# Causal scores of a linear-attention kernel: telling even and odd heads apart on the keys instead of the queries

## The chip, the cores and the metric

The kernel runs on one core of one Trainium2 chip. The metric is the device time of one execution in microseconds (us); the median of three runs is given. Durations of instructions come from one further execution that was profiled.

## The reference, cut to what matters

The input is 8 sequences of 1024 tokens with 256 channels. The first layer is linear attention with 16 heads of 16 channels, the second a feed-forward network whose weights are weighted sums of low-rank factors. Around each stands a residual and a layer norm. The change touches only the attention:

```python
q = jax.nn.elu(apply_rope(q) * SCALE) + 1.0      # (B, N, 16 heads, 16)
k = jax.nn.elu(apply_rope(k) * SCALE) + 1.0
# scan over the tokens of a sequence, for each head:
kv = kv + outer(k_t, v_t);  ks = ks + k_t
out_t = (q_t @ kv) / maximum(q_t . ks, 1e-6)
```

## The kernel before, in words

**Stages.** The attention stage walks over 64 tiles of 128 tokens and ends at about 450 us. Then the two weight matrices of the feed-forward network are composed (to about 545 us), and then the network itself runs. The change touches the attention stage only.

**A tile.** A scan over 128 tokens is done in two halves of 64. For each half, the output is the query times the state at the half's start (`from_state`, L971), plus masked scores times values (`from_scores`, L983). The scores are products of a key and a query within one head, 16 channels deep. Two heads (a pair, 32 channels) share one row group of 32 partitions of TensorE. To keep the two heads of a pair apart, ScalarE copies the transposed queries out of PSUM twice: once multiplied by a column that is 1 for even heads and 0 for odd ones (L489), once by its opposite (L490). Both copies lie in `qT_heads`. The keys are copied once and whole (L495). `scores` (L958) then issues, for 2 blocks of 128 channels, 2 halves of tokens, 2 kinds of head and 4 row groups, one product of a 32x64 block of keys (stationary) and a 32x64 block of masked queries (moving): 32 products. Even heads land on PSUM partitions 0 to 63, odd ones on 64 to 127. In float32 each product is two weight loads and two matmuls, so 64 of each in a tile. `from_state` needs the unmasked queries: GpSimd adds the two copies again into `qT` (`sum_q`, L367, its addition on L373).

**Order.** Every engine has its instructions written out by hand in a function `step(t)`, and they meet by semaphores. A step works on several tiles at once: rotary products for tile t+3, features for t+2, running sum of keys for t+1, transposes, state and scores for t, output for t-1, projection of the output and residual for t-2.

- TensorE (L993): in every eighth step no `add_keys`; `running_sum` (L945), `project_qk` (L894, six 512-column matmuls on L890), transpose of q, `project_v`, transpose of k (L939), `output_projection` (six on L890), wait for `qT_summed`, `from_state` (L979), wait for `v_used`, half the state update (L932), `from_scores` (L989), the other half (L932), wait for `kT_ready` and `qT_ready`, `scores` (L967).
- ScalarE (L497): `split_x` (L425), `features` (relu L459, exp L462), `spread_v` (L444, twice), `move_q` (L489, L490), `move_v` (L432, twice), `move_k` (L495), `split_k` (L452), `move_y` (L480), `move_o` (L471, L472).
- GpSimd (L389): `split_o` (L381), `split_x` (L358), `sum_q` (L373), `split_k` (L364), `rope_sum` (L353), `add_y` (L387).
- VectorE (L741): mask of the carried state (L660), `mask_scores` (L703), `normalise_q` (L716, L718, L720, L723), `finish_features` (L654), rotary cosine (L633), mask of the middle state (L660), rotary sine (L633), statistics (L698).

The relu of tile n on ScalarE waits for `rope_sum` of n on GpSimd (L455). GpSimd's `split_k` waits for ScalarE's `split_k` of the same tile (L363) and stands ahead of `rope_sum` in its queue.

Of the kernel before, what the change touches and what calls it, by code (L numbers as in the profile page):

```python
# [8 lines left out]
ALU = mybir.AluOpType  # L9
ACT = mybir.ActivationFunctionType  # L10
AX = mybir.AxisListType

P = 128
BATCH, SEQ, DIM = 8, 1024, 256
HEADS, HD = 16, 16
HALF = 64
TILES = BATCH * SEQ // P
TILES_PER_SEQ = SEQ // P
KT = DIM // P
# [29 lines left out]
def build_program(nc, xT, x, w_qkv, w_out, consts, tri, rope_table, logits, factors, out):  # L49
    with ExitStack() as ctx:  # L50
        def sb(name, shape, dt=F32):
            return ctx.enter_context(nc.sbuf_tensor(name, shape, dt))

        def sem(name):
            return ctx.enter_context(nc.semaphore(name))
# [10 lines left out]
        def const(name):  # L66
            return const_sb[:, cols[name][0]:cols[name][1]]
# [36 lines left out]
        q_norm = sb("q_norm", [P, 2, DIM])  # L104
        qT = sb("qT", [P, 2, KT, P])

        qT_heads = sb("qT_heads", [P, KT, 2, P])

        tri_raw = qT_heads[:].rearrange("p k a n -> p (k a n)")[:, 0:2 * P]
        kT = sb("kT", [P, KT, P])  # L110

        state_sb = sb("state_sb", [P, 2, 2, KT, PAIR])
        scores_sb = sb("scores_sb", [P, 4, 4, HALF])
# [59 lines left out]
        b_scores = psum[:, 4:8, :]  # L173
        b_v, b_kT, b_qT = bank[4][:, 0:DIM], bank[6][:, 0:DIM], bank[7][:, 0:DIM]

        def flat(a):
# [10 lines left out]
        (topk_step, topk_done, top_exp_done, top_w_done, bcast_ready, factor_w_ready, zeroed, w_high, w_low) = (  # L187
            sem(n) for n in ("topk_step", "topk_done", "top_exp_done", "top_w_done", "bcast_ready",
                             "factor_w_ready", "zeroed", "w_high", "w_low"))
        (qT_summed, k_high, k_low, x_high, x_low, qk_ready, v_ready, qk_used, v_used, v_spread, v_swapped, acc_zeroed, ksum_zeroed,  # L190
         roped_ready, exp_done, relu_done, feat_ready, carry_ready, ksum_ready, ksum_used, den_done,
         den_inv_done, qnorm_ready,
         state_ready, mid_ready, kT_psum, qT_psum, kT_ready, qT_ready, scores_ready,
         scores_masked, o_ready, o_high, o_used, o_low, y_ready, y_used, y_added, stats1_ready) = (sem(n) for n in (
             "qT_summed", "k_high", "k_low", "x_high", "x_low", "qk_ready", "v_ready", "qk_used", "v_used",
             "v_spread", "v_swapped", "acc_zeroed", "ksum_zeroed", "roped_ready", "exp_done", "relu_done", "feat_ready", "carry_ready", "ksum_ready",
             "ksum_used", "den_done", "den_inv_done",
             "qnorm_ready", "state_ready", "mid_ready", "kT_psum", "qT_psum",
# [19 lines left out]
        def has(t, shift):  # L218
            return 0 <= t + shift < TILES

        def loads_of(n):

            return n // 2 + 1

        def at(n, least):
            return n >= least
# [118 lines left out]
        @block.gpsimd  # L345
        def _(pool):
            def rope_sum(n):

                pool.wait_ge(qk_used, n + 1)
                if at(n, 1):  # L350

                    pool.wait_ge(feat_ready, n)
                nc.gpsimd.tensor_tensor(roped, rope_cos, rope_sin, ALU.add).then_inc(roped_ready, 1)  # L353

            def split_x(n, ring):

                pool.wait_ge(x_high, n + 1)
                nc.gpsimd.tensor_tensor(xT_low[:, ring], xT_in[:, ring % 2], xT_high[:, ring].bitcast(F32),  # L358
                                        ALU.subtract).then_inc(x_low, 1)

            def split_k(n, slot):

                pool.wait_ge(k_high, n + 1)  # L363
                nc.gpsimd.tensor_tensor(k_hl[:, slot % 2, 1], feat_k(slot), k_hl[:, slot % 2, 0].bitcast(F32),  # L364
                                        ALU.subtract).then_inc(k_low, 1)

            def sum_q(n, p):  # L367

                pool.wait_ge(qT_ready, 2 * n + 2)
                if at(n, 2):  # L370

                    pool.wait_ge(o_ready, n - 1)
                nc.gpsimd.tensor_tensor(qT[:, p], qT_heads[:, :, 0, :], qT_heads[:, :, 1, :], ALU.add).then_inc(qT_summed, 1)  # L373

            def split_o(n):

                pool.wait_ge(o_used, n + 1)
                if at(n, 1):

                    pool.wait_ge(y_ready, n)  # L380
                nc.gpsimd.tensor_tensor(oT_low, oT[:], oT_high.bitcast(F32), ALU.subtract).then_inc(o_low, 1)  # L381

            def add_y(n, p, loads):
                pool.wait_ge(s_res[p], 16 * loads)
                pool.wait_ge(y_used, n + 1)
                row = stream[:, n, :]
                nc.gpsimd.tensor_tensor(row, y_sb[:], row, ALU.add).then_inc(y_added, 1)  # L387

            def step(t):  # L389
                if has(t, -2):  # L390
                    split_o(t - 2)
                if has(t, 4):
                    split_x(t + 4, (t + 4) % XRING)
                if has(t, 0):
                    sum_q(t, t % 2)
                if has(t, 2):
                    split_k(t + 2, (t + 2) % KRING)
                if has(t, 3):
                    rope_sum(t + 3)
                if has(t, -2):  # L400
                    add_y(t - 2, t % 2, loads_of(t - 2))

            nc.gpsimd.memset(v_pairs[:], 0.0).then_inc(zeroed, 1)
            nc.gpsimd.memset(v_parts[:], 0.0).then_inc(zeroed, 1)
            nc.gpsimd.memset(exponent[:], -0.5).then_inc(zeroed, 1)
            split_x(0, 0)
            tile_steps(step)

            pool.wait_ge(var1_ready, 1)
            pool.wait_ge(zeroed, 3)  # L410
            nc.gpsimd.tensor_tensor(rstd1[:], var1[:], exponent[:], ALU.pow).then_inc(rstd1_ready, 1)
            with pool.Fori(0, GROUPS) as g:

                pool.wait_ge(var2_ready, g + 1)
                nc.gpsimd.tensor_tensor(rstd2[:], var2[:], exponent[:, 0:GROUP], ALU.pow).then_inc(rstd2_ready, 1)  # L415
# [3 lines left out]
        def _(act):  # L419
            copy = nc.scalar.activation  # L420
# [58 lines left out]
                    act.wait_ge(y_added, n)  # L479
                copy(y_sb[:], y_bank(n), ACT.Copy).then_inc(y_used, 1)  # L480

            def move_q(n):

                act.wait_ge(qT_psum, n + 1)
                q = b_qT.rearrange("p (k n) -> p k n", k=KT)
                if at(n, 1):

                    act.wait_ge(qT_summed, n)
                copy(qT_heads[:, :, 0, :], q, ACT.Copy, scale=const("even")).then_inc(qT_ready, 1)  # L489
                copy(qT_heads[:, :, 1, :], q, ACT.Copy, scale=const("odd")).then_inc(qT_ready, 1)  # L490

            def move_k(n):

                act.wait_ge(kT_psum, n + 1)
                copy(kT[:], b_kT.rearrange("p (k n) -> p k n", k=KT), ACT.Copy).then_inc(kT_ready, 1)  # L495

            def step(t):  # L497
                if has(t, 4):
                    split_x(t + 4, (t + 4) % XRING, loads_of(t + 4))
                if has(t, 2):  # L500
                    features(t + 2)
                if has(t, -1):
                    spread_v(t - 1, (t - 1) % 2)
                if has(t, 0):
                    move_q(t)
                    move_v(t, t % 2)
                    move_k(t)
                if has(t, 2):
                    split_k(t + 2, (t + 2) % KRING)
                if has(t, -2):  # L510
                    move_y(t - 2)
                if has(t, -1):
                    move_o(t - 1)
# [369 lines left out]
        def _(pe):  # L883
            mm = nc.tensor.matmul
# [70 lines left out]
                pe.wait_ge(feat_ready, n + 1)  # L955
                transpose(b_kT, feat_k(slot)).then_inc(kT_psum, 1)

            def scores(t):  # L958

                for k in range(KT):  # L960
                    for half in range(2):
                        span = slice(half * HALF, (half + 1) * HALF)
                        column = (2 * k + half) * HALF
                        for odd in range(2):
                            for r in range(4):
                                rows = slice(32 * r, 32 * r + 32)
                                last = mm(b_scores[odd * HALF:(odd + 1) * HALF, r, column:column + HALF],  # L967
                                          kT[rows, k, span], qT_heads[rows, k, odd, span], start=True, stop=True)
                last.then_inc(scores_ready, 1)

            def from_state(o, parity, first):  # L971
# [21 lines left out]
            def step(t):  # L993
                parity = t % 2
# [23 lines left out]
                if has(t, -1):  # L1018

                    pe.wait_ge(s_const, 16)  # L1020
                    pe.wait_ge(qT_summed, t)
                    if at(t, 2):

                        pe.wait_ge(o_used, t - 1)
                    from_state(o_bank(t - 1), 1 - parity, t % TILES_PER_SEQ == 1)
# [14 lines left out]
                if has(t, 0):  # L1040

                    pe.wait_ge(mid_ready, t + 1)
                    add_to_state(1, parity, t % KRING)

                    pe.wait_ge(kT_ready, t + 1)
                    pe.wait_ge(qT_ready, 2 * t + 2)
                    scores(t)


            pe.wait_ge(w_high, KT)  # L1050
# [6 lines left out]
            for fc in range(2):  # L1057
                for half in range(2):
                    last = mm(b_o[half * RANK:(half + 1) * RANK, fc * PAIRS:(fc + 1) * PAIRS],
                              tri_raw[0:2, RANK:2 * RANK], top_w[:, fc, half:TOPK:2], start=True, stop=True)  # L1060
# [148 lines left out]
```

## Time and profile before

| | |
|---|---|
| median of three runs | 923.8 us (923.46, 923.8, 930.28) |
| profiled execution, its own time | 921.68 us |
| its span, first to last instruction | 919.9 us |
| mean granted TensorE clock | 0.991 of 2.4 GHz |
| PE (TensorE matmul) busy | 869.9 us, 95%, 14144 instructions |
| PEld (weight load) busy | 746.7 us, 81%, 14144 instructions |
| DVE (VectorE) busy | 679.2 us, 74% |
| ACT (ScalarE) busy | 560.0 us, 61% |
| POOL (GpSimd) busy | 340.6 us, 37% |

Shares are over the whole span. Matmuls are pipelined, and the profile counts an engine busy from the first start to the last end, so a busy PE can still be paced by something else. "L12" is line 12 of the kernel; SPq is the queue of transfers. An idle time in square brackets stands before the instruction of its row, with what ended it; "issue" is idle time for which the profile shows nothing that was waited for.

### The profile page before, as it was taken

Reading aid. Unit: us, or ns where it says so; the run is one execution under the profiler, and the core shown is the slowest. Engines: PE = TensorE matmul, PEld = TensorE weight load, DVE = VectorE, ACT = ScalarE, POOL = GpSimd, SP = SyncE. Lnnn points to the kernel's source line nnn. Section 1 sums busy time; section 2 is a strip of 40 time slices with the busy share of each in tenths; the row PEclk is TensorE's granted clock in tenths of the full one; section 3 lists DMA queues with packets and bytes.
Section 4 is the critical chain, followed back from the end, with each engine's and each line's share of the span. In section 5 each row is a group of like instructions: output and inputs, shape, how many; then the busy total and the mean of one; then the engine's idle time right before and its main releaser. Section 6 shows DMA issues by size and latency. Waiting matters only on the chain.

```text
span 919.9 us, 35195 instructions
## 1 busy us (share of the span) xinstructions
PE 869.9 (95%) x14144; PEld 746.7 (81%) x14144; DVE 679.2 (74%) x1520; ACT 560.0 (61%) x1294; POOL 340.6 (37%) x408
## 2 busy tenths in 40 slices
PE   3799999999998999999799999999999999999996
PEld 2688888888887888888677997888888888888885
DVE  5688888888887888787566656777777777777764
ACT  3688888888887888787655553444444444444441
POOL 3477777777777777766240000000000000000000
PEclk9899999999999999999999999999999999999998
DMA  5422222222221222211289842222222222222221
GB/s 174 107 67 63 70 61 67 60 68 61 68 72 56 60 68 64 64 56 27 72 217 229 220 101 70 69 68 68 68 68 68 68 68 70 69 69 70 70 53 34
DMA packets 110951, 74.14 MB, mean 81 GB/s; under 512 B 71012, under 2 KB 104420, under 8 KB 110820
## 3 DMA queue, kind: packets, MB, share of 16 engines
q1 hardware_dynamic: 110820, 72.24, 29.6%
q8 instruction: 100, 1.64, 0.7%
q14 instruction: 31, 0.25, 0.1%
HBM read 39.18 MB, written 8.39 MB: 52 GB/s over the span
## 4 chain that ended last, share of the span: by engine, by line
issue 56%; PE 19%; ACT 10%; POOL 10%; DMA 2%; SPq 1%; DVE 1%; POOLq 0%; ACTq 0%; DVEq 0%
PE psum L890 8%; POOL scratch L353 5%; PE psum L967 3%; ACT v_pairs L444 3%; POOL qT L373 3%; POOL w_hl L364 2%; ACT scratch L459 2%; PE psum L945 2%; ACT qT_heads L489 2%; ACT qT_heads L490 2%; PE psum L932 2%; PE psum L989 2%; PE psum L979 1%; PE psum L939 1%; ACT v_parts L432 1%
## 5 line engine op out<-in xcount | busy, mean ns | idle before, releaser
L890 PE MATMUL psum<-wqkv_hl,w_hl 128*128 128x512 f32 (+1 forms) x1536 | 348.5, 375 | 12.9 <-DVE wqkv_hl L621 9.1
L890 PEld LDWEIGHTS psum<-wqkv_hl,w_hl 128*128 128x128 f32 x1536 | 264.1, 191 | 61.1 <-issue 11.5
L1147 PE MATMUL psum<-w_hl,split_store 128*128 128x512 f32 x512 | 181.7, 399 | 0.0
L415 POOL TENSOR_TENSOR rstd<-var,exponent 128x4 f32<-128x4 f32 x16 | 16.1, 1008 | 428.5 <-DVE var L692 428.5
L588 ACT ACTIVATE split_store<-psum 128x512 fp32r<-128x512 f32 x128 | 76.8, 600 | 140.8 <-PE psum L890 140.7
L1149 PE MATMUL psum<-w_hl,split_store 128*128 128x256 f32 x512 | 143.8, 281 | 0.0
L855 DVE TENSOR_TENSOR split_store<-scratch,split_store 128x512 fp32r<-128x512 f32 x128 | 85.8, 685 | 46.1 <-ACT scratch L592 46.0
L1147 PEld LDWEIGHTS psum<-w_hl,split_store 128*128 128x128 f32 x512 | 96.3, 188 | 24.0
L703 DVE TENSOR_TENSOR scores_sb<-psum,const_sb 128x1024 f32<-128x1024 f32 x64 | 78.3, 1224 | 31.8 <-PE psum L967 31.8
L1080 PE MATMUL psum<-split_store 128*128 128x256 f32 (+1 forms) x576 | 92.9, 322 | 5.3 <-DVE split_store L738 5.3
L1149 PEld LDWEIGHTS psum<-w_hl,split_store 128*128 128x128 f32 x512 | 96.8, 189 | 0.8
L1080 PEld LDWEIGHTS psum<-split_store 128*128 128x128 f32 x576 | 81.3, 190 | 16.0 <-DVE split_store L738 9.0
L633 DVE TENSOR_TENSOR scratch<-psum,rope_tab 128x512 f32<-128x512 f32 x128 | 86.9, 681 | 4.9 <-PE psum L890 4.9
L353 POOL TENSOR_TENSOR scratch<-scratch 128x512 f32<-128x512 f32 x64 | 82.2, 1285 | 9.7 <-DVE scratch L633 9.3
L592 ACT ACTIVATE scratch<-psum 128x512 f32<-128x512 f32 x128 | 76.3, 596 | 3.8 <-DVE split_store L855 3.8
L459 ACT ACTIVATE scratch<-scratch 128x512 f32<-128x512 f32 x64 | 40.5, 633 | 60.9 <-POOL scratch L353 60.9
L373 POOL TENSOR_TENSOR qT<-qT_heads 128x256 f32<-128x256 f32 x64 | 49.8, 778 | 72.3 <-ACT qT_heads L490 72.3
L967 PE MATMUL psum<-qT_heads,kT 32*64 32x64 f32 x4096 | 64.1, 232 | 10.3 <-issue 10.0
L967 PEld LDWEIGHTS psum<-qT_heads,kT 32*64 32x64 f32 x4096 | 52.7, 131 | 15.5 <-issue 12.7
L862 DVE TENSOR_TENSOR stream<-psum,stream 128x256 f32 (+1 forms) x64 | 27.2, 424 | 49.9 <-PE psum L1149 48.1
L364 POOL TENSOR_TENSOR w_hl<-feat,w_hl 128x256 fp32r<-128x256 f32 x64 | 46.9, 732 | 40.1 <-ACT w_hl L452 40.1
L890 PE MATMUL psum<-wout_hl,split_store 128*128 128x256 f32 x384 | 60.9, 294 | 0.0
(100 smaller groups left out, 1463.4 us busy)
## 6 DMA issues: line engine op xcount, KB each, us to landing
slot<-factors SPq DMA_DIRECT2D x64, 320.0 KB, 4.3
xT_in<-xT SPq DMA_DIRECT2D x64, 128.0 KB, 2.9
stream<-x SPq DMA_DIRECT2D x64, 128.0 KB, 2.9
v_parts<-v_parts SPq DMA_DIRECT2D x128, 64.0 KB, 2.0
scratch<-stream SPq DMA_DIRECT2D x16, 512.0 KB, 3.0
out<-stream SPq DMA_DIRECT2D x16, 512.0 KB, 2.9
v_parts<-feat SPq DMA_DIRECT2D x240, 32.0 KB, 1.9
slot<-w_qkv SPq DMA_DIRECT2D x2, 384.0 KB, 3.9
```

Of the source, the lines that this page charges most:

```text
L353: nc.gpsimd.tensor_tensor(roped, rope_cos, rope_sin, ALU.add).then_inc(roped_ready, 1)
L373: nc.gpsimd.tensor_tensor(qT[:, p], qT_heads[:, :, 0, :], qT_heads[:, :, 1, :], ALU.add).then_inc(qT_summed, 1)
L588: copy(hT_hl[:, 0, f, :], bank[f % RING], ACT.Gelu_apprx_tanh)
L592: copy(gelu_out[:, f % 2], bank[f % RING], ACT.Gelu_apprx_tanh).then_inc(h_act, 1)
L633: return nc.vector.tensor_tensor(to, qk[:, :, ::-1, :] if sine else qk, table, ALU.mult)
L703: nc.vector.tensor_tensor(scores_sb[:], b_scores[:, :, 0:4 * HALF].rearrange("p r (h q) -> p r h q", h=4), const("score_mask").unsqueeze(1 ...
L855: nc.vector.tensor_tensor(hT_hl[:, 1, f, :], gelu_out[:, f % 2], hT_hl[:, 0, f, :].bitcast(F32), ALU.subtract).then_inc(h_low, 1)
L890: product = mm(to, left[a], right[b], start=start and first and i == 0, stop=(last and i == 2) or not start, skip_group_check=not start)
L967: last = mm(b_scores[odd * HALF:(odd + 1) * HALF, r, column:column + HALF], kT[rows, k, span], qT_heads[rows, k, odd, span], start=True, s ...
L1080: last = mm(to, part[a][:, left], part[b][:, right], start=start and i == 0, stop=True, skip_group_check=True)
L1147: mm(to.rearrange("p (a n) -> p a n", a=2), high, w2_hl[:, :, f, :], start=(f == 0), stop=True, skip_group_check=True)
L1149: last = mm(to[:, DIM:2 * DIM], low, w2_hl[:, 0, f, :], start=False, stop=True, skip_group_check=True)
```

## The change

The masked copies are made of the keys: `kT_heads` holds, for each block of channels and each half of 64 tokens, the even heads' keys and then the odd heads' keys, 128 columns side by side. They become one stationary block of 32x128 for each row group, and the unmasked queries are streamed once: 16 products instead of 32. ScalarE copies the queries once, unmasked, straight into `qT`, so `sum_q` and the semaphore `qT_summed` go. The results land where they did.

```diff
-        qT_heads = sb("qT_heads", [P, KT, 2, P])
-        kT = sb("kT", [P, KT, P])
+        kT_heads = sb("kT_heads", [P, KT, 2, 2, HALF])
...
-            def sum_q(n, p):
-                pool.wait_ge(qT_ready, 2 * n + 2)
-                if at(n, 2):
-                    pool.wait_ge(o_ready, n - 1)
-                nc.gpsimd.tensor_tensor(qT[:, p], qT_heads[:, :, 0, :], qT_heads[:, :, 1, :], ALU.add).then_inc(qT_summed, 1)
...
-                if has(t, 0):
-                    sum_q(t, t % 2)
...
-            def move_q(n):
+            def move_q(n, p):
                 act.wait_ge(qT_psum, n + 1)
-                q = b_qT.rearrange("p (k n) -> p k n", k=KT)
-                if at(n, 1):
-                    act.wait_ge(qT_summed, n)
-                copy(qT_heads[:, :, 0, :], q, ACT.Copy, scale=const("even")).then_inc(qT_ready, 1)
-                copy(qT_heads[:, :, 1, :], q, ACT.Copy, scale=const("odd")).then_inc(qT_ready, 1)
+                if at(n, 2):
+                    act.wait_ge(o_ready, n - 1)
+                copy(qT[:, p], b_qT.rearrange("p (k n) -> p k n", k=KT), ACT.Copy).then_inc(qT_ready, 1)
             def move_k(n):
                 act.wait_ge(kT_psum, n + 1)
-                copy(kT[:], b_kT.rearrange("p (k n) -> p k n", k=KT), ACT.Copy).then_inc(kT_ready, 1)
+                if at(n, 1):
+                    act.wait_ge(scores_ready, n)
+                k = b_kT.rearrange("p (k h n) -> p k h n", k=KT, h=2)
+                copy(kT_heads[:, :, :, 0, :], k, ACT.Copy, scale=const("even"))
+                copy(kT_heads[:, :, :, 1, :], k, ACT.Copy, scale=const("odd")).then_inc(kT_ready, 1)
...
-                        for odd in range(2):
-                            for r in range(4):
-                                rows = slice(32 * r, 32 * r + 32)
-                                last = mm(b_scores[odd * HALF:(odd + 1) * HALF, r, column:column + HALF],
-                                          kT[rows, k, span], qT_heads[rows, k, odd, span], start=True, stop=True)
+                        for r in range(4):
+                            rows = slice(32 * r, 32 * r + 32)
+                            last = mm(b_scores[:, r, column:column + HALF],
+                                      kT_heads[rows, k, half].rearrange("p a n -> p (a n)"),
+                                      qT[rows, parity, k, half * HALF:(half + 1) * HALF], start=True, stop=True)
...
-                    pe.wait_ge(qT_summed, t)
...
-                    pe.wait_ge(qT_ready, 2 * t + 2)
-                    scores(t)
+                    pe.wait_ge(qT_ready, t + 1)
+                    scores(parity)
```

## Rows read from the trace of the kernel before

**Rows 1.** Windows: busy us (x instructions) of each engine, granted clock, DMA share, GB/s

```profile
200.00:300.00 100.00, 96.14 (x2780) 84.85 (x2779) 82.73 (x169) 81.71 (x214) 73.36 (x92) 1.00 0.23 63
```

**Rows 2.** Source line L967, the scores: ns min/median/max, first and last start; idle before

```profile
L967 PEld LDWEIGHTS psum<-qT_heads,kT x4096: 127/131/227, 33.4 to 446.2; 32*64 32x64 f32 x196
L967 PE MATMUL psum<-qT_heads,kT x4096: 211/217/363, 33.4 to 446.3; 32*64 32x64 f32 x196
...
  issue: 22.7, 30
```

**Rows 3.** Timeline of PE, an undisturbed tile: start us, us, engine line, instructions merged

```profile
273.77 0.91 PE L967 MATMUL psum<-qT_heads,kT 32*64 32x64 f32 x64
274.62 0.74 PE L945 MATMUL psum<-w_hl 128*128 128x256 f32 x4
...
278.54 0.65 PE L979 MATMUL psum<-qT,state_sb 32*32 32x64 f32 x32
...
279.26 0.63 PE L989 MATMUL psum<-scores_sb,v_pairs 128*32 128x64 f32 x32
279.80 0.33 PE L932 MATMUL psum<-v_parts,feat 128*32 128x32 f32 x16
280.06 0.30 PE L967 MATMUL psum<-qT_heads,kT 32*64 32x64 f32 x6
```

**Rows 4.** Timeline of all engines, 53.0 to 59.6 us

```profile
53.00 0.73 POOL L364 TENSOR_TENSOR w_hl<-feat,w_hl 128x256 fp32r<-128x256 f32 x1 [0.63 <-ACT w_hl L452]
...
53.21 0.91 PE L967 MATMUL psum<-qT_heads,kT 32*64 32x64 f32 x64
...
53.70 1.28 POOL L353 TENSOR_TENSOR scratch<-scratch 128x512 f32<-128x512 f32 x1
...
55.01 0.63 ACT L459 ACTIVATE scratch<-scratch 128x512 f32<-128x512 f32 x1 [0.88 <-POOL scratch L353]
...
57.07 0.47 ACT L489 ACTIVATE qT_heads<-psum,const_sb 128x256 f32<-128x256 f32 x1
...
57.44 0.47 ACT L490 ACTIVATE qT_heads<-psum,const_sb 128x256 f32<-128x256 f32 x1
57.80 0.76 ACT L432 ACTIVATE v_parts<-psum 64x256 f32<-64x256 f32 x2
...
58.58 0.38 ACT L495 ACTIVATE kT<-psum 128x256 f32<-128x256 f32 x1
...
58.86 0.41 ACT L452 ACTIVATE w_hl<-feat 128x256 fp32r<-128x256 f32 x1
...
59.34 0.73 POOL L364 TENSOR_TENSOR w_hl<-feat,w_hl 128x256 fp32r<-128x256 f32 x1 [0.63 <-ACT w_hl L452]
...
59.55 0.31 PE L967 MATMUL psum<-qT_heads,kT 32*64 32x64 f32 x8
```

**Rows 5.** Timeline of PE, the scores of a tile with a long gap

```profile
293.89 0.86 PE L967 MATMUL psum<-qT_heads,kT 32*64 32x64 f32 x58
296.25 0.34 PE L967 MATMUL psum<-qT_heads,kT 32*64 32x64 f32 x6 [1.49 <-issue]
```

**Rows 6.** DMA queue of instructions: packets, MB, share of 16 engines

```profile
q8 instruction: 100, 1.64, 0.7%
```

**Rows 7.** Timelines of stretches cut short, L945 and L967: what starts in them

```profile
235.78 0.30 PEld L945 LDWEIGHTS psum<-w_hl 128*128 128x128 f32 x2
...
235.78 0.54 PEld L945 LDWEIGHTS psum<-w_hl 128*128 128x128 f32 x4
...
234.94 0.32 PE L967 MATMUL psum<-qT_heads,kT 32*64 32x64 f32 x9
```

**Rows 8.** Groups by line and form, 60 to 440 us: busy us, mean ns, idle before, releaser

```profile
L945 PEld LDWEIGHTS psum<-w_hl 128*128 128x128 f32 x218 | 29.4, 188 | 3.9
...
L939 PEld LDWEIGHTS psum<-const_sb,feat 128*128 128x128 f32 x116 | 13.8, 141 | 0.0
```

**Rows 9.** Who waited for whom on GpSimd, 60 to 440 us: us, times, longest

```profile
POOL qT L373 <- ACT qT_heads L490: 62.0, 58, 2.5
```

More of the change, by code:

```diff
@@ L105, in build_program @@
         qT = sb("qT", [P, 2, KT, P])
-        qT_heads = sb("qT_heads", [P, KT, 2, P])
-        tri_raw = qT_heads[:].rearrange("p k a n -> p (k a n)")[:, 0:2 * P]
-        kT = sb("kT", [P, KT, P])
+        kT_heads = sb("kT_heads", [P, KT, 2, 2, HALF])
+        tri_raw = kT_heads[:].rearrange("p k h a n -> p (k h a n)")[:, 0:2 * P]
         state_sb = sb("state_sb", [P, 2, 2, KT, PAIR])
@@ L189, in build_program @@
                              "factor_w_ready", "zeroed", "w_high", "w_low"))
-        (qT_summed, k_high, k_low, x_high, x_low, qk_ready, v_ready, qk_used, v_used, v_spread, v_swapped, acc_zeroed, ksum_zeroed,
+        (k_high, k_low, x_high, x_low, qk_ready, v_ready, qk_used, v_used, v_spread, v_swapped, acc_zeroed, ksum_zeroed,
          roped_ready, exp_done, relu_done, feat_ready, carry_ready, ksum_ready, ksum_used, den_done,
@@ L194, in build_program @@
          scores_masked, o_ready, o_high, o_used, o_low, y_ready, y_used, y_added, stats1_ready) = (sem(n) for n in (
-             "qT_summed", "k_high", "k_low", "x_high", "x_low", "qk_ready", "v_ready", "qk_used", "v_used",
+             "k_high", "k_low", "x_high", "x_low", "qk_ready", "v_ready", "qk_used", "v_used",
              "v_spread", "v_swapped", "acc_zeroed", "ksum_zeroed", "roped_ready", "exp_done", "relu_done", "feat_ready", "carry_ready", "ksum_ready",
@@ L504, in step @@
                 if has(t, 0):
-                    move_q(t)
+                    move_q(t, t % 2)
                     move_v(t, t % 2)
@@ L956, in transpose_k, with scores @@
                 transpose(b_kT, feat_k(slot)).then_inc(kT_psum, 1)
-            def scores(t):
+            def scores(parity):
                 for k in range(KT):
                     for half in range(2):
-                        span = slice(half * HALF, (half + 1) * HALF)
                         column = (2 * k + half) * HALF
-                        for odd in range(2):
-                            for r in range(4):
-                                rows = slice(32 * r, 32 * r + 32)
-                                last = mm(b_scores[odd * HALF:(odd + 1) * HALF, r, column:column + HALF],
-                                          kT[rows, k, span], qT_heads[rows, k, odd, span], start=True, stop=True)
+                        for r in range(4):
[3 more added lines that the diff above has]
+                                      qT[rows, parity, k, half * HALF:(half + 1) * HALF], start=True, stop=True)
                 last.then_inc(scores_ready, 1)
```

## The prediction

> **What bounds the kernel now.** I read the windows first, to see which engine has no room in the attention stage. Between 200 and 300 us PE's matmuls are busy 96% of the time, weight loads and VectorE some 85% and 83%, ScalarE 82%, GpSimd 73%, at a granted clock of 1.00, so 2.4 GHz [rows 1]. So PE is the first suspect, but busy is not paced. The source line of the scores gives the period: 64 tiles, first start 33.4, last 446.3, hence 412.9/63 = 6.55 us a tile [rows 2]. The same rows name 22.7 us of idle time that ends in "issue", 30 times, loads and matmuls counted separately.
>
> Then the timeline, to see what a tile is made of. In an undisturbed tile PE goes from scores to scores in 280.06 - 273.77 = 6.29 us with no gap [rows 3]. Next, the same timeline for another place, 53.21 to 59.55: here the period is 6.34 us, and it is not PE that sets it [rows 4]. A ring of ScalarE and GpSimd closes in exactly that time: GpSimd's `split_k` (53.00) is followed at 53.70 by `rope_sum`, this releases the relu at 55.01, then come exp, spread, L489, L490, L432, L495 and L452, and the next `split_k` starts at 59.34, after waiting for L452. 59.34 - 53.00 = 6.34, with no slack but the hand-overs. So there are two paces: PE 6.29, ring 6.34. The mean of 6.55 is above both by 0.21 to 0.26 us.
>
> The rest is in gaps: 58 of the 64 matmuls of the scores, then 1.49 us of nothing, then the other 6 [rows 5]. Nothing is waited for. My reading is that the instructions are late: they come in 100 packets of together 1.64 MB, 16.4 KB each [rows 6]. PE's 28,288 loads and matmuls make that some 58 bytes an instruction, or about 280 instructions a packet. A tile has 186 pairs of load and matmul, 160 of them in the dense stretch from `from_state` (278.54) to the end of the scores (280.06 + 0.84, by 53.21 to 54.05, which is 280.90), so 320 instructions in 2.36 us, more than a whole packet. Where a packet ends in there, the next is not there yet.
>
> **The change, part by part.**
>
> *Ring, ScalarE.* L489 and L490 take from 57.07 to 57.80, 0.73 us; L495 takes 58.58 to 58.86, 0.28 us to the next start [rows 4]. After the change the single copy is the unscaled one (0.28) and the pair of scaled ones is that of the keys (0.73). The sum stays 1.01 us. The ring stays at 6.34 us. `v_used` comes 0.45 us earlier in it, and `kT_ready` when it does now: the keys' copies would start at 58.13 and 58.50, and with 0.47 the second ends at 58.97; L495 ended at 58.96. The scores started at 59.55, so 0.58 us of cover is left; beyond it each delay would be PE's. The new waits for `o_ready` and `scores_ready` are for work of an earlier step, done some 3 us before: 0, and behind them would queue all of ScalarE's step.
>
> *Ring, GpSimd.* L373 goes. It waited 62.0 us in 58 tiles for L490 [rows 9], and behind it `split_k` waits another 0.63 us for L452 [rows 4]. So GpSimd gives up work that was beside the ring, and gains only a longer wait at L364: 0 us. What hides it now is that wait. PE's wait for `qT_summed` also goes; `from_state` follows with no gap [rows 3]: 0.
>
> *PE, the scores.* Before, 64 loads of 64 columns and 64 matmuls of 64 columns, eight tiles of the array at a time. The first round of eight shows the price of one: the ninth matmul starts 0.32 - 0.217 = about 0.105 us after the first [rows 7, 2], which is one load and one matmul of 64 columns, about 0.053 each if they cost alike per column. Eight rounds of 0.059 or so would be 0.47, yet the block takes 0.84 us from its start to L945's [rows 3, 4]: the second half is slower, paced by something else than the array, likely the dispatch.
> After, there are 32 pairs, again in eight rounds, now of four row groups. The matmul has 64 columns as before, so 0.053 us. The load has 128 columns, and no row shows one with 32 rows in float32. Bounds from rows: the loads of L945, 128 columns, come 0.30 - 0.189 = 0.11 us after each other at the start, when nothing holds them back, and (0.54 - 0.189)/3 = 0.117 over four [rows 7, 8]. That is the upper price. The lower: the loads of L939, float32 and 128 columns as well, last 0.141 where L945's last 0.188 and the scores' with 64 columns 0.131 [rows 8, 2]; if 0.053 of the 0.131 is the columns' part, 0.078 is fixed, and L939's columns cost 0.063, so a round would be 0.063 to 0.067. I take 0.111, because 64 columns at 0.053 and 128 at 0.11 are one line and L939 is a transpose.
> So if loads run behind matmuls, the block is 8 x 0.111 for the loads, 0.053 for the last matmul, 0.02 for its stagger, and 0.10 until L945 starts (now 0.15 from the last matmul's start to L945, of which 0.053 is that matmul) = 1.06 us. Against 0.84 that is +0.22 us. PE's own period becomes 6.29 + 0.22 = 6.51.
> The Trainium skill, "TensorE: Matmul & The Clock Gate", section on LDWEIGHTS, says that a weight load costs by its columns, not by its rows, and that 32x128 takes as long as 128x128. By that rule the halved number of loads saves nothing; it speaks against the lower price, and the trace agrees for 64 against 128 columns, with 0.053 and 0.11 us.
>
> *PE, the gaps.* The dense stretch becomes 128 pairs, 256 instructions, less than one packet, and takes 2.36 + 0.22 = 2.58 us: 99 instructions a microsecond instead of 136. A tile needs 308 in place of 372. I expect nearly all of the 0.21 to 0.26 us a tile to go, and leave 0.02. Both bounds: 0 and all of it remaining.
>
> *Sum.* One tile in eight has no `add_keys`, 0.24 us less on PE (two of L945's four at 0.12), so it falls back to the ring's 6.34. Mean after: (7 x 6.51 + 6.34)/8 + 0.02 = 6.51. Against 6.55: -0.04 us x 63 = -2.5 us. The profiled execution took 921.68 (span 919.9, 1.8 around it), so it becomes 919.2. The median of the runs is 2.1 above the profiled one, so the forecast is 921.3 us: two effects of some 14 us each that cancel.
>
> **The rivals.**
>
> 1. *Cheap loads.* Loads at L939's price: the block is 8 x 0.067 + 0.17 = 0.71 us, PE's period 6.16, the gaps gone. Then the ring decides: 6.34 in place of 6.55, -0.21 x 63 = -13 us, 910.5 us. For it: the 0.141 of L939. Against it: the 0.11 of L945. Even here the ring takes half of what PE gains.
> 2. *Loads that don't hide (slower).* If a row group's next load waits until its matmul ends, a round is 0.111 + 0.053 + about 0.01 = 0.17, the block 1.36 + 0.11 = 1.47, PE's period 6.92, gaps gone: +0.33 x 63 = +21 us with the eighth tiles taken into account, 944 us. It decides, with a loss of over 1%, as soon as a round costs more than 0.14. Against it: `from_scores`, all rows and 32 columns, runs at (0.63 - 0.22)/31 = 0.013 us a matmul [rows 3], taking 0.22 for one as in [rows 2], 0.053 for four at a time, so nothing but the matmul. For it: those are other shapes of the array, and the scores' shape is new.
> The same page of the Trainium skill says in its section on packing small matmuls that a load overlaps running matmuls only where its row group differs. By that rule this rival would hold; `from_scores` shows a load under the matmuls of the same rows in this kernel, so I give it little.
> 3. *The gaps stay.* If they aren't the instructions' lateness, or move to another place: (7 x 6.51 + 6.34)/8 + 0.2 = 6.69, +0.14 x 63 = +9 us, 933 us. For it: L945 and L890 follow at once. Against it: the gap lies inside a block of one line that waits for nothing [rows 5].
>
> **How the numbers follow.** Forecast 0.50, cheap loads 0.25, loads that don't hide 0.12, gaps that stay 0.13. The range 8 times in 10 goes from 908 (cheap loads, with 2 us for the spread of runs) to 935 (gaps that stay); it leaves out rival 2 and a little below. A measurement of this kernel tells about 1%, 9 us, from no change. Faster by over 1% is rival 1 and a fifth of the forecast's own spread to loads of 0.10 (together 0.31), slower is rival 2 and half of rival 3 (0.19), the rest 0.50 lies within 1%.
>
> **What would show it.** The scores' loads, 32x128, with a mean near 0.184 and 64 columns' matmuls near 0.22; the block L967 to L945 at 1.06 us; PE's period in undisturbed tiles 6.51; "issue" before the scores down from 22.7 us to under 4; some 86 packets of instructions (100 less the 14% of loads and matmuls that go); relu still waiting for GpSimd, but ScalarE with slack; L364's wait longer by what L373 took. A block under 0.8 us with the period at 6.34 means rival 1, one near 1.4 rival 2, gaps of over 1 us at another line rival 3.

## The result and the profile after

| | before | after |
|---|---|---|
| median | 924.55 us (4 runs, 923.46 to 930.28) | 915.84 us (4 runs, 914.79 to 917.01) |
| profiled execution | 921.68 us, span 919.9 | 914.79 us, span 913.0 |
| ratio of the runs | | 0.9885, 95% interval 0.9855 to 0.9915 |

By the ratio of the runs the changed kernel is 1.15% faster; the two medians alone differ by 8.7 us, 0.94%. The forecast was 921.3 us, 0.3% faster; the sign and the range (908 to 935) held, the size was too small.

The source line of the scores is read first, as in [rows 2]. Columns: instructions, ns min/median/max, first and last start.

```profile
L958 PEld LDWEIGHTS psum<-qT,kT_heads x2048: 181/187/188, 32.4 to 438.0; 32*128 32x128 f32 x187
L958 PE MATMUL psum<-qT,kT_heads x2048: 269/270/319, 32.4 to 438.0; 32*128 32x64 f32 x187
its engine sat idle before it (us, times) until:
who waited for it (us, times):
  DVE scores_sb L696: 30.1, 63
```

The period by these rows is (438.0 - 32.4)/63 = 6.44 us, where it was 6.55. (The last start in such a row is that of the last instruction, so both figures hold the length of the last block; from a tile's first product to the next tile's, the means over the stage are 6.42 and 6.54.) The list under "its engine sat idle" is empty: 22.7 us of "issue" are gone, a sum in which a gap counts once for the loads and once for the matmuls. A weight load of 32x128 has a median of 187 ns.

The timeline of PE shows a full tile and, from 238.61, a short one (compare [rows 3]):

```profile
238.61 1.12 PE L958 MATMUL psum<-qT,kT_heads 32*128 32x64 f32 x32
239.66 0.74 PE L938 MATMUL psum<-w_hl 128*128 128x256 f32 x4
...
243.59 0.43 PE L971 MATMUL psum<-qT,state_sb 32*32 32x64 f32 x16
...
244.89 0.45 PE L958 MATMUL psum<-qT,kT_heads 32*128 32x64 f32 x8
...
270.88 1.12 PE L958 MATMUL psum<-qT,kT_heads 32*128 32x64 f32 x32
271.93 0.74 PE L938 MATMUL psum<-w_hl 128*128 128x256 f32 x4
...
275.85 0.65 PE L971 MATMUL psum<-qT,state_sb 32*32 32x64 f32 x32
...
277.38 0.34 PE L958 MATMUL psum<-qT,kT_heads 32*128 32x64 f32 x4
```

The block of scores takes 271.93 - 270.88 = 1.05 us (it was 0.84), the full tile 277.38 - 270.88 = 6.50 us (it was 6.29). The tile from 238.61 takes 6.28: once in a sequence `from_state` does one half only, 16 matmuls in place of 32. Of eight tiles one is short for this reason and one for the lack of `add_keys` (6.26 to 6.27 us).

The queue of instructions, against [rows 6], and who waited for whom between 60 and 430 us, against [rows 9]:

```profile
q8 instruction: 84, 1.38, 0.7%
```

```profile
POOL w_hl L364 <- ACT w_hl L442: 136.9, 57, 3.1
ACT scratch L449 <- POOL scratch L353: 48.8, 57, 1.1
DVE state_sb L653 <- PE psum L925: 28.3, 57, 0.8
DVE scores_sb L696 <- PE psum L958: 26.5, 58, 0.8
```

GpSimd gave up its sum and waits 2.4 us a tile for ScalarE instead. PE has waits of 1 to 2 us in all here. It is busy 368.6 of 370 us in this stretch, and it alone paces the tile.

So two things happened to PE. The block without a gap got 0.21 us longer, and the gaps vanished. From the start times of tiles 9 to 56: with its gaps the block took 1.14 us on average, 0.30 more than an undisturbed one, and takes 1.05 now; the rest of the tile went from 5.45 to 5.39. What the loads waited for in the kernel before, between 60 and 430 us, shows both parts; none of these three lines is left in the changed kernel:

```profile
PEld psum L967 <- issue: 12.7, 17, 1.7
PEld psum L932 <- ACT v_parts L432: 2.7, 12, 0.3
PEld psum L890 <- issue: 1.1, 3, 0.5
```

### The profile page after: what moved, and what is told of

The parts are those of the page before. It is cut to its first block, busy times and chain, and to the rows that moved or that the text cites. A ratio compares the mean times of both kernels' runs of the same rounds, so it can differ in the third digit from the quotient of the medians.

```text
span 913.0 us, 31034 instructions
## 1 busy us (share of the span) xinstructions
PE 877.2 (96%) x12096; PEld 756.7 (83%) x12096; DVE 673.1 (74%) x1520; ACT 564.5 (62%) x1294; POOL 289.9 (32%) x344
## 4 chain that ended last, share of the span: by engine, by line
issue 51%; PE 45%; SPq 1%; DMA 1%; DVE 1%; POOL 1%; ACT 0%; POOLq 0%; DVEq 0%
PE psum L883 19%; PE psum L958 7%; PE psum L938 4%; PE psum L971 4%; PE psum L925 3%; PE psum L981 3%; PE psum L932 3%; PE psum L1071 1%; DMA xT_in<-xT 1%; SPq L268 1%; DMA slot<-w_qkv 0%; SPq L267 0%; DVE scores_sb L696 0%; POOL rstd L405 0%; DVE scratch L626 0%
## 5 line engine op out<-in xcount | busy, mean ns | idle before, releaser
L883 PE MATMUL psum<-wqkv_hl,w_hl 128*128 128x512 f32 (+1 forms) x1536 | 348.4, 375 | 12.0 <-DVE wqkv_hl L614 8.9
L883 PEld LDWEIGHTS psum<-wqkv_hl,w_hl 128*128 128x128 f32 x1536 | 264.3, 191 | 59.9 <-issue 10.1
L958 PE MATMUL psum<-qT,kT_heads 32*128 32x64 f32 x2048 | 71.8, 276 | 0.0
L958 PEld LDWEIGHTS psum<-qT,kT_heads 32*128 32x128 f32 x2048 | 63.0, 186 | 2.6
L883 PE MATMUL psum<-wout_hl,split_store 128*128 128x256 f32 x384 | 60.9, 294 | 0.0
L434 ACT ACTIVATE v_pairs<-v_parts 64x256 f32<-64x256 f32 x128 | 52.3, 408 | 2.9 <-DMA v_parts<-v_parts 2.2
```

The source lines that it names most:

```text
L434: last = copy(v_pairs[rows, :, :, odd * HD:(odd + 1) * HD], src, ACT.Copy)
L883: product = mm(to, left[a], right[b], start=start and first and i == 0, stop=(last and i == 2) or not start, skip_group_check=not start)
L958: last = mm(b_scores[:, r, column:column + HALF], kT_heads[rows, k, half].rearrange("p a n -> p (a n)"), qT[rows, parity, k, half * HALF:( ...
```

## The experiments

Each kernel is compared with the kernel before on the same chip (923 to 934 us on the chips of these runs), so ratios and spans count, not times across tables. The kernels for which only a span is given (e2, e3, e4, f2, f4) ran once.

**1. The old shape on TensorE, everything else changed.** It separates PE's part from ScalarE's and GpSimd's.

```diff
-                        for r in range(4):
-                            last = mm(b_scores[:, r, column:column + HALF],
-                                      kT_heads[rows, k, half].rearrange("p a n -> p (a n)"), ...
+                        for odd in range(2):
+                            for r in range(4):
+                                last = mm(b_scores[odd * HALF:(odd + 1) * HALF, r, column:column + HALF],
+                                          kT_heads[rows, k, half, odd], ...
```

> The changed kernel with the old shape on TensorE: masked keys and no sum on GpSimd stay, but each masked block of 64 key columns is again a product of its own (32x64, 64 pairs of load and matmul a tile). Theory (all of the change is on PE: a longer block of scores, and no gaps for late instructions): block of scores 0.84 us again, gaps before or in the scores again some 20 us in the trace, time as before, 922 to 926 us. Rival (the gaps or the gain come from ScalarE's and GpSimd's part, the queries' two copies and their sum): gaps stay away and the time is 910 to 914, better than either.

Measured: ratio 1.0035, interval 1.0013 to 1.0056. The source line, with its idle time:

```profile
L959 PEld LDWEIGHTS psum<-qT,kT_heads x4096: 127/131/227, 33.5 to 458.8; 32*64 32x64 f32 x196
...
  issue: 36.3, 39
```

The gaps are back, 36.3 us in the same double count, and with them all of the time. ScalarE's and GpSimd's part of the change brings nothing by itself; whether it costs the 0.35% stays open, since the gaps of one execution differ from those of the next, and so does what follows them. The timeline of PE shows the longest:

```profile
298.77 0.86 PE L959 MATMUL psum<-qT,kT_heads 32*64 32x64 f32 x59
301.87 0.33 PE L959 MATMUL psum<-qT,kT_heads 32*64 32x64 f32 x5 [2.23 <-issue]
302.13 0.73 PE L938 MATMUL psum<-w_hl 128*128 128x256 f32 x4
302.70 2.55 PE L883 MATMUL psum<-wqkv_hl,w_hl 128*128 128x512 f32 x6
```

After 2.23 us of idleness the six 512-column matmuls take 2.55 us in place of 1.57, and windows name a lower clock there (columns: stretch, its length, PE busy and instructions, granted clock, DMA share, GB/s):

```profile
296.00:302.00 6.00, 3.77 (x172) 1.00 0.23 68
302.00:305.00 3.00, 3.00 (x15) 0.66 0.03 5
305.00:308.00 3.00, 3.00 (x37) 0.78 0.00 0
```

A clock between the two levels in a window means part of it at 1.2 GHz. Three tiles of this execution took 9.9 to 10.2 us in that way: a long gap is paid twice.

**2. Half of the query columns.** Is the new block paced by its loads or by its matmuls?

```diff
-                            last = mm(b_scores[:, r, column:column + HALF],
+                            last = mm(b_scores[:, r, column:column + HALF // 2],
...
-                                      qT[rows, parity, k, half * HALF:(half + 1) * HALF], ...
+                                      qT[rows, parity, k, half * HALF:half * HALF + HALF // 2], ...
```

> The changed kernel, but each score matmul streams only 32 of the 64 query columns; half of the scores is left out (the banks are zeroed once at the start). Theory (128-column loads pace the block, one round of four in 0.107 us): the block L958 to the running sum goes from 1.05 to about 1.02 us, period of a full tile 6.47, span 911. Rival (the matmuls or their writes to PSUM pace it): the block falls to about 0.6 to 0.7 us and the tile to the ring's 6.34 or below, span 906 or less.

Measured: span 913.0, as in the changed kernel and not the expected 911, since the first tile took 8.74 us in place of 6.34. In the timeline of PE:

```profile
228.06 1.09 PE L959 MATMUL psum<-qT,kT_heads 32*128 32x32 f32 x32
229.08 0.38 PE L939 MATMUL psum<-w_hl 128*128 128x256 f32 x1
```

1.02 us with half of the streaming, 1.05 with all of it, and full tiles of 6.46 us. The loads of 128 columns pace the block. The trace's starts agree: after the first two rounds, at 108 to 110 ns, rounds of four loads follow each other at 112 ns here and in the changed kernel alike.

**3. Only the even heads, then with the order on GpSimd or on ScalarE changed.** These test the price of a 64-column load, and the ring.

```diff
-                            last = mm(b_scores[:, r, column:column + HALF],
-                                      kT_heads[rows, k, half].rearrange("p a n -> p (a n)"),
+                            last = mm(b_scores[0:HALF, r, column:column + HALF],
+                                      kT_heads[rows, k, half, 0],
```

> The changed kernel, but only the even heads' 64 key columns are loaded and multiplied (32x64, still 32 pairs); the odd heads' scores are left out (banks zeroed once). Theory of loads: a round falls to 0.056 to 0.059 us, the block from 1.05 to about 0.63 us, so PE alone would need 6.08 us in a full tile. Theory of the ring of ScalarE and GpSimd: the tile cannot go below about 6.34, mean 6.34, span about 907. Rival (no ring, or a much looser one; in the changed kernel two tiles of eight ran at 6.27): mean of 6.02, span about 887.

> As e3_even_only (odd heads' scores left out), and on GpSimd rope_sum stands ahead of split_k, so that the relu no longer waits behind split_k and so behind the rest of ScalarE's step. Theory (the ring goes through split_k): the ring opens, the mean tile falls from 6.34 to about 6.02 us, span 887. Rival (another ring or VectorE holds the tile): no more than 2 us below e3_even_only.

> As e3_even_only (the odd heads' scores left out, banks zeroed once), with ScalarE's split_k ahead of move_k. There every tile took 6.34 to 6.35 us, whatever PE needed. Theory (that is the ring ScalarE - GpSimd through split_k, rope_sum and the relu, and this takes 0.7 us out of it): full tiles fall to PE's own 6.24 us, the two short ones of eight to about 6.0, mean 6.18, span 895. Rival (something else holds 6.34, as VectorE): span stays within 2 us of 905.

The order on GpSimd (first) and on ScalarE (second):

```diff
+                if has(t, 3):
+                    rope_sum(t + 3)
                 if has(t, 2):
                     split_k(t + 2, (t + 2) % KRING)
-                if has(t, 3):
-                    rope_sum(t + 3)
```

```diff
-                    move_k(t)
                 if has(t, 2):
                     split_k(t + 2, (t + 2) % KRING)
+                if has(t, 0):
+                    move_k(t)
```

Measured: spans 905.2, 991.2 and 898.1 us. The timeline of e3_even_only:

```profile
260.81 0.69 PE L959 MATMUL psum<-qT,kT_heads 32*64 32x64 f32 x32
...
261.00 0.42 DVE L691 BATCH_NORM_STATS2 stats<-stream 128x6 f32<-128x256 f32 x1
...
261.34 0.21 DVE L653 TENSOR_TENSOR state_sb<-psum,const_sb 128x64 f32<-128x64 f32 x1
...
261.60 0.74 PE L939 MATMUL psum<-w_hl 128*128 128x256 f32 x4
...
267.15 0.28 PE L959 MATMUL psum<-qT,kT_heads 32*64 32x64 f32 x4
```

The tile is 267.15 - 260.81 = 6.34 us. The block, expected at 0.63, is 0.79, though its matmuls are issued in 0.69 - 0.22 = 0.47 us. What comes late is `carry` on VectorE (L653): it masks the state of the tile just finished, PE's next step waits for it, and it ends at 261.55. The waits of this kernel, 60 to 430 us:

```profile
PEld psum L939 <- DVE state_sb L653: 12.5, 46, 0.5
...
PEld psum L926 <- ACT v_parts L422: 9.7, 44, 0.4
```

The scores thus cover a hand-over that takes 0.79 us. The kernel before, at 0.84, was 0.05 us above that floor: with this order on VectorE, rival 1's block of 0.71 could not have been.

The floor is one of order. VectorE is busy without a break when the state is done: the statistics of another tile (L691) stand ahead of `carry` in its queue. In this run's first three tiles, whose steps hold no statistics yet, `carry` starts 0.20 us after the scores instead of 0.53, PE doesn't wait, and the block is 0.62 us, as expected for the loads. Statistics behind `carry` were not tried.

With ScalarE's `split_k` ahead, PE's timeline shows the ring open:

```profile
250.17 0.69 PE L960 MATMUL psum<-qT,kT_heads 32*64 32x64 f32 x32
250.96 0.74 PE L940 MATMUL psum<-w_hl 128*128 128x256 f32 x4
...
256.42 0.69 PE L960 MATMUL psum<-qT,kT_heads 32*64 32x64 f32 x32
```

6.25 us, PE's own time with its 0.79 us block, and the span falls by 7.1 us. (10 were expected. Tiles 9 to 56 have a mean of 6.18, as expected, where e3_even_only had 6.36; the first and the last tile took 2.6 us more than there.) The ring of [rows 4] was real, and it went through `split_k`.

The swap on GpSimd was a miss: 887 was expected. It made the kernel 86 us slower than e3_even_only, since PE's running sum waits for the very `split_k` that was put back. Its waits over the whole span:

```profile
POOL scratch L353 <- DVE scratch L626: 238.6, 64, 6.6
...
PE psum L939 <- POOL w_hl L364: 75.8, 63, 3.4
```

`rope_sum` waits for the rotary products of the same step, those for PE's projection, and that stands behind the running sum, which waits for `split_k` behind `rope_sum`. The edit closed a ring longer than the one it opened.

**4. The changed kernel with `split_k` early.** Is the ring worth anything in it?

> The changed kernel with one edit on ScalarE: split_k stands ahead of move_k, so GpSimd's split_k and rope_sum, and with them the relu, start some 0.7 us earlier. Theory (the changed kernel is paced by PE alone; the ring of 6.34 us is slack in it, its mean tile 6.44): nothing, 915 to 917 us, period of full tiles 6.50. Rival (the ring still costs something, by timing of the tiles that PE could do in 6.27): 1 to 5 us less.

Measured: ratio 0.9899, interval 0.9870 to 0.9927, against 0.9885 (0.9855 to 0.9915) for the changed kernel: no difference that these runs can tell. Its full tiles are at 6.50 us.

**5. Number of instructions or shape: more pairs ahead of the new block, and a mixed block.**

> The changed kernel with 32 pairs of 32x64 more in front of each tile's scores (products of the first 128 channels, written again afterwards by the same values): 372 loads and matmuls a tile, as before, with the new block behind them. PE work grows by about 0.35 us a tile. Theory (the gaps come from the number of instructions in a dense stretch, 320 again, more than one packet of 256): gaps that end in issue come back, 5 to 20 us in the trace, 100 packets. Rival (the gaps belong to the old block's pace or shape alone): no gap over 0.2 us, mean tile 6.75 to 6.8, span 936.

```diff
+                for half in range(2):
+                    for odd in range(2):
+                        for r in range(4):
+                            mm(b_scores[odd * HALF:(odd + 1) * HALF, r, half * HALF:(half + 1) * HALF],
+                               kT_heads[rows, 0, half, odd], qT[rows, parity, 0, ...], start=True, stop=True)
                 for k in range(KT):
```

Measured: span 952.6, 100 packets, and at its scores, L965:

```profile
its engine sat idle before it (us, times) until:
  issue: 9.6, 14
```

The new shape, which had no gap at all, has gaps once the tile has 372 loads and matmuls again, in a dense stretch of 320. (The extra pairs cost 0.42 us a tile, not 0.35; with them and the gaps the mean tile is 7.06.) The mixed block computes the first 128 channels in the old shape and the others in the new one:

> The changed kernel with half of the scores (the first 128 channels) in the old shape, 32x64, and half in the new one, 32x128: 48 pairs a tile. Theory by prices (0.059 a round of eight in the old shape while instructions are queued, 0.112 a round of four in the new, one change of shape inside at about 0.1): block 0.95 to 1.0 us, mean tile 6.36 to 6.40, held from below by the ring, no long gaps, 911 to 914 us. Rival (a change of shape costs more, or the gaps come back with 340 instructions a tile): 917 us or more.

```diff
+                        if k == 0:
+                            for odd in range(2):
+                                for r in range(4):
+                                    mm(b_scores[odd * HALF:(odd + 1) * HALF, r, column:column + HALF],
+                                       kT_heads[rows, k, half, odd], ...)
+                            continue
```

Measured: ratio 0.9916 (0.9887 to 0.9945). PE's timeline:

```profile
222.12 0.49 PE L960 MATMUL psum<-qT,kT_heads 32*64 32x64 f32 x32
222.54 0.92 PE L966 MATMUL psum<-qT,kT_heads 32*128 32x64 f32 x16
223.39 0.73 PE L938 MATMUL psum<-w_hl 128*128 128x256 f32 x4
```

In a tile with no gap the parts take 0.42 and 0.60 us (in this one the second took 0.85), 1.02 in all: the change of shape inside, a step of 0.20 us between two loads, eats what the cheaper loads save. Gaps are back too, at the scores and, up to 1.0 us long, at the projection behind them (L883). A miss by 0.02 to 0.07 us on the block and by 0.11 or more on the mean tile, 6.51 us; no better than the changed kernel.

Then I counted, in the trace of each kernel, PE's instructions (loads, matmuls and its sequencer's own) up to every gap inside a block of scores between 44 and 430 us. A gap is here a step of over 0.23 us from one start to the next, since a change of shape alone makes 0.20:

```
kernel             gaps at the scores   count modulo 256
before                  17              193 in all 17
e1_old_shape            19              193 in all 19
e3_even_only             4              193 in all 4
f3_mixed                 5              193 in all 5
f4_extra_pairs           8              193 in all 8
g1_scores_later          1              193 (experiment 6)
after                    0
```

54 gaps in six kernels, each at the same place of one grid of 256 instructions. That is one packet: the changed kernel has 16 packets fewer (100 and 84) and 28,288 - 24,192 = 4096 loads and matmuls fewer, 256 for each packet of 16.4 KB. And every one of the 54 gaps ends 1.2 to 1.6 us after the transfer of a packet of that queue has ended. They are late instructions. The four of e3_even_only, with the changed kernel's 308 loads and matmuls a tile, show that pace counts beside number: its block takes 0.79 us where the changed kernel's takes 1.05.

**6. The old shape with the dense stretch broken up.** If so, the 64 pairs could stay when slow matmuls stand between them and the rest. The edit below comes on top of e1_old_shape's.

```diff
                 if has(t, 1):
                     running_sum(t + 1, 1 - parity)
+                if has(t, -1):
+                    pe.wait_ge(kT_ready, t)
+                    pe.wait_ge(qT_ready, t)
+                    scores(1 - parity)
...
-                    pe.wait_ge(kT_ready, t + 1)
-                    pe.wait_ge(qT_ready, t + 1)
-                    scores(parity)
```

> The changed kernel itself, measured on the same chip as the next two. Every theory: 0.985 to 0.992 of the kernel before.

> e1_old_shape (masked keys, 32x64, 64 pairs, 372 loads and matmuls a tile), with the scores of a tile issued after the running sum of the next step instead of ahead of it. The instructions are the same, but the dense stretch of 320 is broken after 192 by the slow matmuls of L938 (0.58 us), so a packet of 256 takes longer to use up. Theory (gaps are late instructions): gaps fall from 36 us in the trace to under 10, the block stays 0.84, tiles run at PE's 6.29 or the ring's 6.34, and the mean goes from 6.75 to about 6.4, ratio 0.985 to 0.99. Rival (VectorE, whose mask of the scores now comes 0.6 us later, holds up the transposes or the state): no gaps, but a period of 6.45 or more, ratio 0.99 to 1.01.

> g1_scores_later with ScalarE's split_k ahead of move_k (f1_split_early's edit), which opens the ring. Theory: PE alone then paces the tile, full ones 6.29 and short ones 6.05, mean 6.23 to 6.3, ratio 0.975 to 0.98, better than the changed kernel. Rival (VectorE's later mask): same as g1_scores_later within 0.3%.

Measured: the changed kernel again 0.9842 (0.9819 to 0.9865); g1 1.0441 (1.0416 to 1.0467); g2 1.0443 (1.0421 to 1.0465). PE and VectorE in g1's timeline:

```profile
251.37 0.42 DVE L691 BATCH_NORM_STATS2 stats<-stream 128x6 f32<-128x256 f32 x1
...
251.70 0.21 DVE L653 TENSOR_TENSOR state_sb<-psum,const_sb 128x64 f32<-128x64 f32 x1
...
251.96 0.50 PE L938 MATMUL psum<-w_hl 128*128 128x256 f32 x2 [0.72 <-DVE state_sb L653]
252.39 0.91 PE L959 MATMUL psum<-qT,kT_heads 32*64 32x64 f32 x64
```

The gaps did go: 1.0 us of "issue" in 3 entries is left, of which two are one gap at 419.9 us, on the grid like the others, and one stands in the last tile. The block stayed short. But with the scores out of its way PE waits 0.72 us in the open for `carry`, the hand-over that they had covered, again behind the statistics. The period is 7.27 us, 0.98 above PE's 6.29, and this wait is 0.72 of it; I had named VectorE as the rival, but for the mask of the scores, and at 0.16 us. The theory of the gaps held, its times did not. g2, which opens the ring too, was expected at 0.975 to 0.98 and moved nothing. No version tried beats the changed kernel.

## Why the prediction was right or wrong

- **Gaps as late instructions.** Right, and more than I allowed: I left 0.02 us a tile, 0 stayed. Experiments 1, 5 and 6, the grid and the ends of the gaps show the cause. A packet holds 256 instructions, where I had worked out some 280. What slows the second half of an undisturbed old block stays open: in e1_old_shape the first five rounds of eight start 0.055 to 0.059 us apart, the sixth 0.20 after the fifth, the last two 0.066 to 0.067 apart.
- **The block paced by 128-column loads, 1.06 us.** Right: 1.05, a round 0.112 where I took 0.111. Experiment 2 excludes the matmuls. The Trainium skill, "TensorE: Matmul & The Clock Gate", section on LDWEIGHTS, whose rule (a load costs by its columns, so 32x128 is as dear as 128x128) I weighed there, agrees: 187 ns as median here, 188 as mean for 128x128 [rows 8], and 0.112 us a round against the 0.11 that I had read from the 128x128 loads. The lower price, from the transposes' loads, was wrong.
- **Loads that don't hide (rival 2).** Wrong: a round is 0.112 us with matmuls of 0.053 behind loads of the same row groups. The same page's section on packing small matmuls, by which a load overlaps only other row groups, isn't borne out in this shape: load and matmul in turn would make 0.165.
- **ScalarE and GpSimd: 0.** Right for the time: experiment 1 gives no gain. In the trace something did move. The 2.7 us of waiting for `v_parts` (L432), which the sum left out, are gone between 60 and 430 us in the changed kernel and in e1_old_shape alike, so `v_used` coming earlier may have removed them; it was not tested by itself.
- **The ring at 6.34 us as a floor.** Right as a ring (e3_even_only ran in it, f2 opened it), but applied where it does not bind. This is the step that failed, with the count of short tiles: "One tile in eight has no `add_keys` [...] so it falls back to the ring's 6.34". Two in eight are short, since `from_state` is halved at each sequence's start, and they ran at 6.26 to 6.28: a ring holds a row of tiles, not one tile between others of 6.50, in which it gains 0.16 us of lead each. With 6 x 6.50 and 2 x 6.27 the mean is 6.44, as measured for tiles 9 to 56; I had 6.51.
- **The sum.** -0.04 x 63 = -2.5 us became -0.116 x 63 = -7.3; the spans differ by 6.9. Of the 0.07 us a tile that I missed, about 0.05 are the short tiles and 0.02 the gaps. By the ratio the gain lies past the bound of 1% to which I gave 0.31 (0.25 and a fifth of 0.50 would even make 0.35), but not by the road meant there: rival 1 did not come. The likeliest case had the right mechanism with two terms too coarse for a difference of two larger ones. That the range held is partly luck, since its lower end was put there for the cheap loads.

## What to carry to other kernels

Count instructions as well as matmuls: a stretch of small products that uses up a packet of instructions faster than the next arrives stalls wherever its packet ends, and fewer, larger products can win although their block gets longer. When two loops of nearly equal period share a kernel, the slower one binds only over a run of tiles; mean over the tiles as they come before calling it a floor. And ask of each block what hand-over it covers before it is shortened or moved, and what stands ahead of that hand-over: here the scores hid 0.79 us until VectorE's `carry`, of which 0.33 were another tile's statistics.

## What the runs showed of the hardware beyond that

- Array tiles side by side, in float32: a round of eight 32x64 products costs 0.055 to 0.059 us in the first half of the old block and 0.066 at its end; a round of four 32x128 products costs 0.112, whether it streams 32 columns or 64.
- PE's instructions come in packets of 256 (16.4 KB). Where PE had run out of them, in the 54 gaps counted above, it went on 1.2 to 1.6 us after the transfer of a packet had ended.
- Some gaps of PE are followed by a spell partly at 1.2 GHz: one of 2.23 us in e1_old_shape by three microseconds at a mean clock of 0.66, one of 0.71 us in f4_extra_pairs by six at 0.80. The one of 1.49 us in [rows 5] was not. What tells them apart stays open.
